# One indirect DMA at a time on GpSimd: a wait ahead of every scatter, gather and weight fetch

## The chip, the cores and the metric

The kernel runs on one core of one Trainium2 chip. The metric is the device time of one execution in microseconds (us). The engines are named as the profile names them: PE is TensorE, ACT is ScalarE, DVE is VectorE, POOL is GpSimd, SP is SyncE, which issues most of the plain DMAs.

## What is computed

Four layers. Each is a cross-attention of 1024 query tokens (128 wide, 16 heads of 8) over 6404 context tokens, followed by a mixture-of-experts FFN with 8 experts and the top 2 for each token. Layers 0, 1 and 3 use a softmax over the scores, layer 2 a sigmoid. Cut to what matters, in the notation of the reference:

```
scores = einsum('bhqd,bhkd->bhqk', q, k) / sqrt(8)      # 16 heads, 1024 x 6404
attn   = softmax(scores)                                # sigmoid in layer 2
ctx    = einsum('bhqk,bhkd->bhqd', attn, v); out = ctx @ Wo.T + bo
weights, idx = top_k(router(x), 2)                      # 8 experts
exp_x[e, slot] = x[token]                               # tokens sorted by expert
exp_out = expert FFN of exp_x;  y = sum of 2 weighted rows of exp_out for each token
```

## The kernel before, in words

The attention is cut into 32 phases: four layers, two halves ("units") of 512 queries each, four groups of four heads. A phase runs 51 key tiles. For each tile PE makes the scores (lines 1454 and 1458), ACT takes the exponential of two heads at once (`exp`, line 1639), and PE multiplies with the values (`av`, line 1473). Two pairs of PSUM banks hold scores, and six buffers (`RING`) hold the exponentials. Beside this DVE reduces score maxima for a later phase (line 1733) from `max` matmuls (line 1494).

The FFN of a unit runs inside the attention of the phases after it. There are ten FFN passes: one for each unit, and two for the two units of layer 1. Below they are counted 1 to 10: passes 1 and 2 are layer 0, 3 to 6 are layer 1, 7 and 8 are layer 2, 9 and 10 are layer 3. Pass 10 comes after all attention, with nothing beside it.

A pass has these steps:

- `scat`: POOL scatters 512 token rows twice into the DRAM buffer `xslot`, sorted by expert, as 8 indirect DMAs of 128 rows of 512 bytes (64 KB each). SP then loads `xslot` back (`xload`, 4 DMAs, line 2233), once the last scatter has landed.
- `win`, `wout`: for each of 15 slot tiles POOL fetches the weights of the tile's expert by an indirect DMA of 128 rows, one for the up and one for the down projection. The 30 fetches go through a ring of six buffers (`W_RING`), so that fetch i waits until the use of fetch i-6 is done. A `win` carries 196 to 264 KB. A `wout` carries 131 KB, but 262 KB in layer 2.
- PE turns the loaded tokens (`gT`, line 1568), makes the up projection (line 1578) and the down projection (line 1589). In layers 0 and 1 (but not in passes 5 and 6) and in pass 9 the gate is formed by three POOL operations for each tile (lines 2128, 2134 and 2137), in the other gated passes by DVE.
- SP writes the results to the DRAM buffer `yslot` (`yput`, line 2238, 4 DMAs). After the last one POOL gathers them for each token (`yget`, 8 indirect DMAs of 64 KB, in two groups c = 0 and 1), and DVE adds each group up when its four have landed (`ysum`, line 2013).

The order of instructions on every engine is fixed before the kernel is built, by a planner (`Plan`) that steps through a model of the engines with costs such as `scat=5.2`, `yget=5.2`, `win=1.3` (us of POOL for four scatters, four gathers, one fetch). Each engine then runs its own list in order and waits on semaphores. The change doesn't touch the planner or its costs, so the order on every engine stays as it is. POOL's list also holds the layer norms (lines 2059 to 2089), the splitting of keys (`ksplit`, 2155 to 2164), the query sums (`qadd`, 2144) and the filling of the query buffers (`fill`, 2040), among the DMAs.

The waits go through a small class. `own.wait_ge(name, n)` puts a wait on semaphore `name` reaching `n` ahead of the engine's next instruction, and leaves it out if the same or a higher count was already awaited there.

Of the kernel before, what the change touches and what calls it, by code (L numbers as in the profile page):

```python
# [52 lines left out]
DVE_SPLITS = 4  # L53
FIRST_SPLITS = 4
W_RING = 6
W_LEN = 516
H_RING = 4
GELUS = 3
# [238 lines left out]
def fetch_before(what, key):  # L297

    i = FETCHES.index((what, key))
    return weights_used(*FETCHES[i - W_RING]) if i >= W_RING else None  # L300

# [257 lines left out]
def last_steps():  # L559
# [12 lines left out]
              scat=5.2, yget=5.2, rexp=0.3),  # L572
# [659 lines left out]
def build(nc, A, out):  # L1232
    ctx = ExitStack()
    with ctx:
# [796 lines left out]
        def gpsimd(o):  # L2031
            own = Waiter(pool, sem)
            full = [P, QT, D]
            for s in o.of("POOL"):
                if s.what == "fill":
                    p, = s.key
# [4 lines left out]
                elif s.what == "bvadd":  # L2041
                    u, = s.key
# [5 lines left out]
                elif s.what == "boadd":  # L2048
                    u, = s.key
# [4 lines left out]
                elif s.what == "center":  # L2054
                    u, tag = s.key
# [4 lines left out]
                elif s.what == "square":  # L2060
                    u, tag = s.key
                    x = zs if tag[0] == "r" else xn
                    if tag == "r0":
                        own.wait_ge(*o.sem("zcopy", u))
                    elif tag == "r1":
                        own.wait_ge(*o.sem("ysum", u, 0, 1))
                    else:
                        own.wait_ge(*o.sem("center", u, tag))
                    pool.tensor_tensor(sq, x[:], x[:], ALU.mult).then_inc(sem["bgG"], 1)
                elif s.what == "var":  # L2070
                    eps = 1e-6 if s.key[1][0] == "r" else 1e-5
                    own.wait_ge(*o.sem("sumsq", *s.key))
                    pool.tensor_scalar(stat[:, 1, :], stat[:, 0, :], 1.0 / D, eps, ALU.mult, ALU.add).then_inc(sem["bgG"], 1)
                elif s.what == "rstd":
                    own.wait_ge(*o.sem("var", *s.key))
                    pool.tensor_tensor(stat[:, 3, :], stat[:, 1, :], minus_half[:], ALU.pow).then_inc(sem["bgG"], 1)
                elif s.what == "scale":
                    u, tag = s.key
                    x = zs if tag[0] == "r" else xn
                    own.wait_ge(*o.sem("rstd", u, tag))  # L2080
                    pool.tensor_tensor(xn[:], x[:], broadcast(stat[:, 3, :].unsqueeze(2), full), ALU.mult).then_inc(sem["bgG"], 1)
                elif s.what == "weight":
                    u, tag = s.key
                    own.wait_ge(*o.sem("wffn", 1))
                    own.wait_ge(*o.sem("scale", u, tag))
                    pool.tensor_tensor(xn[:], xn[:], broadcast(normw[:].unsqueeze(1), full), ALU.mult).then_inc(sem["bgG"], 1)
                elif s.what == "zcopy":
                    own.wait_ge(*o.sem("scale", *s.key, "f"))
                    pool.tensor_copy(zs[:], xn[:]).then_inc(sem["bgG"], 1)
                elif s.what == "zadd":  # L2090
                    u, = s.key
                    x = xs[:, tiles(u % 2), :]
                    own.wait_ge(*o.sem("ysum", u, last_pass(u), 1))
                    pool.tensor_tensor(x, x, zs[:], ALU.add).then_inc(sem["bgG"], 1)
                elif s.what == "scat":
                    u, lp, c = s.key
                    own.wait_ge(*o.sem("slotc", u, lp))
                    own.wait_ge(*(o.sem("weight", u, f"r{lp}") if unit(u)[0] == 1 else o.sem("scale", u, "f")))
                    if pass_before(u, lp):
                        for i in range(len(FOURS)):  # L2100
                            own.wait_ge(*o.sem("xload", *pass_before(u, lp), i))
                    for t in range(QT):
                        to = bass.IndirectOffsetOnAxis(ap=slot[:, QT * c + t:QT * c + t + 1], axis=0)
                        pool.indirect_dma_start(xslot, to, xn[:, t, :], None).then_inc(sem["d_scat"], 16)
                elif s.what in ("win", "wout"):
                    u, lp, j = s.key
                    w, f = o.wslot[s.what, s.key], FFN[unit(u)[0]]
                    n = 4 * f["fs"] + 4 * (unit(u)[0] == 3) if s.what == "win" else f["nk"] * D
                    own.wait_ge(*o.sem("slotd", u, lp))
                    if fetch_before(s.what, s.key):  # L2110
                        used, k = fetch_before(s.what, s.key)
                        own.wait_ge(*o.sem(used, *k))
                    at = bass.IndirectOffsetOnAxis(ap=widx[:, j:j + 1], axis=0)
                    pool.indirect_dma_start(W[:, w, 0:n], None, A[f"{s.what}{unit(u)[0]}"], at).then_inc(sem[f"d_w{w}"], 16)  # L2114
                elif s.what == "yget":
                    u, lp, c = s.key
                    own.wait_ge(*o.sem("slotc", u, lp))
                    own.wait_ge(*o.sem("yput", u, lp, len(FOURS) - 1))
                    for t in range(QT):
                        at = bass.IndirectOffsetOnAxis(ap=slot[:, QT * c + t:QT * c + t + 1], axis=0)  # L2120
                        pool.indirect_dma_start(y12[:, QT * c + t, :], None, yslot, at).then_inc(sem[f"d_yget{c}"], 16)
                elif s.what == "gatea":
                    u, lp, j = s.key
                    fs = FFN[unit(u)[0]]["fs"]
                    a, g = ag[0:fs, j % 2, 0:2 * P], ag[0:fs, j % 2, 2 * P:4 * P]
                    own.wait_ge(*o.sem("agc", u, lp, j))
                    own.wait_ge(*o.sem("tanh", u, lp, j))
                    pool.tensor_tensor(a, a, g, ALU.mult).then_inc(sem["bgG"], 1)
                elif s.what == "gateb":
                    u, lp, j = s.key  # L2130
                    fs = FFN[unit(u)[0]]["fs"]
                    t = tb[0:fs, j % 2, :]
                    own.wait_ge(*o.sem("tanh", u, lp, j))
                    pool.tensor_scalar(t, t, 1.0, None, ALU.add).then_inc(sem["bgG"], 1)
                    own.wait_ge(*o.sem("down", u, lp, j - H_RING))
                    pool.wait_ge(sem["bgG"], o.before("gateb", u, lp, j) + 1)
                    pool.tensor_tensor(hT[0:fs, j % H_RING, :], t, ag[0:fs, j % 2, 0:2 * P], ALU.mult).then_inc(sem["bgG"], 1)
                elif s.what == "rexp":
                    own.wait_ge(*o.sem("routeh", *s.key))
                    pool.tensor_tensor(t2[:], e_s[:], t1[:], ALU.pow).then_inc(sem["bgG"], 1)  # L2140
                elif s.what == "qadd":
                    u, g = s.key
                    own.wait_ge(*o.sem("qsplit", u, g))
                    pool.tensor_tensor(Qst[:, g, block(u % 2)], q32[:, g, :], q16[:, g, :], ALU.add).then_inc(sem["bgG"], 1)
                elif s.what == "ksplit":
                    l, n = s.key
                    c, pair = SPLITS[n]
                    hi, lo = halves(l, n)
                    w = CH if pair else chunk_of(c)
                    k = kb32[:, 0 if pair else c % 2, 0:w]  # L2150
                    before = o.before("ksplit", l, n)
                    own.wait_ge(*o.sem("kc", l, 2 * c + 1 if pair else c))
                    if pair:
                        own.wait_ge(*o.sem("ksplit", l, n - 1))
                        pool.tensor_tensor(k, k, kb32[:, 1, 0:w], ALU.subtract).then_inc(sem["bgG"], 1)
                        before += 1
                        pool.wait_ge(sem["bgG"], before)
                    if l:
                        own.wait_ge(*(o.sem("kput", l, n - 2) if n >= 2 else o.sem("kput", l - 1, len(SPLITS) - 1 - n)))
                    elif n >= FIRST_SPLITS:  # L2160
                        own.wait_ge(*o.sem("kput", 0, n - FIRST_SPLITS))
                    pool.tensor_copy(hi[:, 0:w], k).then_inc(sem["bgG"], 1)  # L2162
                    pool.wait_ge(sem["bgG"], before + 1)
                    pool.tensor_tensor(lo[:, 0:w], k, hi[:, 0:w], ALU.subtract).then_inc(sem["bgG"], 1)
# [346 lines left out]
        n = nc.values_load(mcount[0:1, 0:1], min_val=0, max_val=P)  # L2511
# [97 lines left out]
```

## Time and profile before

| | |
|---|---|
| median of 3 runs | 4157.28 us (4155.37 to 4157.85) |
| the profiled execution | 4142.94 us |
| its span, first to last instruction | 4137.4 us |
| outside the span | 5.5 us |
| busy share of the span | PE 92%, ACT 87%, DVE 71%, POOL 22% |
| mean granted PE clock | 0.94 of full speed |
| indirect DMAs (all on POOL) | 460 = 10 passes x (8 + 30 + 8) |
| bytes they move | 71.5 MB of 190.9 MB |

The busy share of PE is that of pipelined matmuls whose ends are modelled. It shows where PE has work, not that it is at its peak. POOL is busy for 22% of the span, and 447 of its 905 us are the issuing of the 460 indirect DMAs.

### The profile page before, as it was taken

What the parts mean: (1) busy time and instruction counts of PE and PEld (TensorE: products, weight loads), DVE (VectorE), ACT (ScalarE), POOL (GpSimd) and SP (SyncE); (2) the same over time, 40 slices, a digit from 0 to 9 for tenths busy, and PEclk for the clock granted to TensorE, in tenths of its full rate; (3) what the DMA queues carried; (4) which work ended last, traced back from release to release, by engine and by line L of the source; (5) the groups of instructions that cost most, each with busy time, mean ns of one, the idle gap of its engine ahead of it and who ended that gap; (6) DMA issues with size and microseconds to landing.
All of it is one profiled execution on the core that took longest, in us unless ns stands there. A gap on an engine that the chain in (4) does not pass through costs nothing.

```text
span 4137.4 us, 89007 instructions
## 1 busy us (share of the span) xinstructions
PE 3798.8 (92%) x36332; PEld 1174.3 (28%) x36332; DVE 2927.1 (71%) x6154; ACT 3586.9 (87%) x4076; POOL 904.9 (22%) x1004
## 2 busy tenths in 40 slices
PE   8899998999989999898999989899998999899993
PEld 2222222322223322333222323242222332222223
DVE  6899997988979989685560323229498588799803
ACT  4699998999989989786999778789998999889980
POOL 3000003221033221536101443330001110221114
PEclk7699999999999999998999989999999999999996
DMA  6211112110012111213000323220001210111003
GB/s 156 74 30 38 26 26 58 45 27 20 14 55 62 41 39 33 71 42 87 22 15 19 105 76 93 66 83 16 17 18 43 59 37 14 33 41 31 13 11 90
DMA packets 155581, 190.92 MB, mean 46 GB/s; under 512 B 34728, under 2 KB 110512, under 8 KB 155088
## 3 DMA queue, kind: packets, MB, share of 16 engines
q1 hardware_dynamic: 129648, 113.27, 10.7%
q0 software_dynamic: 24800, 71.53, 5.9%
q8 instruction: 287, 4.70, 0.5%
q14 instruction: 126, 1.03, 0.1%
q10 hardware_dynamic: 720, 0.40, 0.0%
HBM read 146.66 MB, written 39.40 MB: 45 GB/s over the span
## 4 chain that ended last, share of the span: by engine, by line
PE 49%; ACT 28%; issue 7%; DVE 6%; another core or an unknown queue 3%; POOL 2%; DMA 0%; ACTq 0%; POOLq 0%; DVEq 0%
PE av L1473 23%; ACT prob L1639 23%; PE scores L1458 13%; DVE mpart L1733 4%; ACT above L1648 3%; PE side L1494 3%; PE scores L1578 2%; PE side L1589 2%; DVE above L1737 1%; PE scores L1485 1%; PE side L1578 1%; PE scores L1616 1%; PE scores L1612 1%; POOL W L2114 1%
## 5 line engine op out<-in xcount | busy, mean ns | idle before, releaser
L1639 ACT ACTIVATE prob<-scores 128x1024 f32<-128x1024 f32 (+1 forms) x3100 | 2975.5, 1111 | 260.0 <-PE scores L1458 106.5
L1733 DVE TENSOR_REDUCE mpart<-side 128x1 f32<-128x512 f32 (+1 forms) x3648 | 2185.9, 656 | 298.6 <-PE side L1494 211.4
L1473 PE MATMUL av<-prob,VB 128*9 128x256 f32 (+1 forms) x10792 | 961.2, 432 | 0.5
L1473 PE MATMUL av<-prob,VA 128*9 128x256 f32 (+1 forms) x10624 | 953.1, 434 | 0.8 <-issue 0.2
L1458 PE MATMUL scores<-QP,KA 32*128 32x512 f16 x3070 | 606.3, 395 | 116.8 <-ACT prob L1639 60.6
L1458 PE MATMUL scores<-QP,KB 32*128 32x512 f16 x3068 | 601.6, 391 | 62.2 <-ACT prob L1639 36.9
L1494 PE MATMUL side<-KA,QP 32*128 32x512 f16 (+1 forms) x2144 | 602.8, 394 | 20.3 <-DVE mpart L1733 13.2
L1494 PE MATMUL side<-KB,QP 32*128 32x512 f16 (+1 forms) x2176 | 567.5, 383 | 18.9 <-DVE mpart L1733 13.4
L1737 DVE CUSTOM_DVE_ANT_0 above<-side,above 128x512 f32<-128x512 f32 x672 | 445.9, 685 | 73.8 <-PE side L1494 50.1
L1648 ACT ACTIVATE above<-scores 128x1024 f32<-128x1024 f32 x336 | 361.5, 1076 | 67.7 <-DVE mpart L1737 40.4
L1458 PEld LDWEIGHTS scores<-QP,KA 32*128 32x128 f16 x3070 | 143.8, 91 | 793.2 <-ACT prob L1639 580.2
L1458 PEld LDWEIGHTS scores<-QP,KB 32*128 32x128 f16 x3068 | 143.3, 91 | 723.5 <-ACT prob L1639 571.5
L1473 PEld LDWEIGHTS av<-prob,VB 128*9 128x9 f32 x10792 | 166.2, 89 | 328.3 <-issue 311.7
L1473 PEld LDWEIGHTS av<-prob,VA 128*9 128x9 f32 x10624 | 162.9, 89 | 319.7 <-issue 304.6
L2114 POOL DMA_INDIRECT W<-in_wout,widx x150 | 143.8, 958 | 484.3 <-PE side L1589 309.6
L2040 POOL COPY QP<-Qst 128x512 f16<-128x512 f16 x32 | 20.0, 626 | 979.5 <-PE scores L1454 846.8
L2114 POOL DMA_INDIRECT W<-in_win,widx x150 | 148.4, 989 | 315.1 <-PE scores L1578 110.5
L1494 PEld LDWEIGHTS side<-KA,QP 32*128 32x128 f16 x2144 | 152.1, 91 | 195.0 <-DVE mpart L1733 142.2
L1494 PEld LDWEIGHTS side<-KB,QP 32*128 32x128 f16 x2176 | 148.4, 91 | 116.5 <-DVE mpart L1733 74.0
L1639 ACT ACTIVATE prob<-side 128x1024 f32<-128x1024 f32 x132 | 155.5, 1178 | 17.7 <-remote 9.5
L2162 POOL CAST hi<-kb 128x512 f16<-128x512 f32 (+1 forms) x49 | 29.5, 602 | 587.0 <-ACT kb L1712 543.0
L2004 DVE COPY slots<-side 128x128 f32<-128x128 f32 x150 | 43.3, 289 | 158.7 <-PE side L1589 154.8
(232 smaller groups left out, 2556.5 us busy)
## 6 DMA issues: line engine op xcount, KB each, us to landing
KA<-kstacks SPq DMA_DIRECT2D x384, 48.0 KB
KB<-kstacks SPq DMA_DIRECT2D x384, 48.0 KB
kstacks<-hi SPq DMA_DIRECT2D x100, 128.0 KB
ctxc<-in_ctxT SPq DMA_DIRECT2D x36, 256.0 KB
slots<-xslot SPq DMA_DIRECT2D x30, 256.0 KB
yslot<-slots SPq DMA_DIRECT2D x30, 256.0 KB
gates<-in_mask SPq DMA_DIRECT2D x16, 400.2 KB, 3.5
kstacks<-lo SPq DMA_DIRECT2D x50, 128.0 KB
```

Source lines behind the costliest of these rows:

```text
L1458: last = pe.matmul(pair[:, j, :], K[p % 2][rows(h), kt * P:kt * P + P], QP[p % 3][rows(h), :], start=True, stop=True)
L1473: last = pe.matmul(AV[ROWS * h:ROWS * h + VC, cols], v, at, start=kt == 0, stop=kt == LAST)
L1485: last = pe.matmul(pair[:, j, :], QP[p % 3][rows(h), qt * P:(qt + 1) * P], K[p % 2][rows(h), difference(i)], start=True, stop=True)
L1494: pe.matmul(bank[:, 0:chunk_of(c)], QP[p % 3][rows(h), qt * P:(qt + 1) * P], K[p % 2][rows(h), chunk(c)], start=True, stop=True).then_inc( ...
L1578: last = pe.matmul(bank[0:fs, i * P:(i + 1) * P], W[:, w, i * fs:(i + 1) * fs], xgT[:, j * P:(j + 1) * P], start=True, stop=True)
L1589: last = pe.matmul(bank[:, 0:D], h[:, c * P:(c + 1) * P], W[0:fs, w, c * D:(c + 1) * D], start=c == 0, stop=c == nk - 1)
L1639: act.activation(dst, src, ACT.Exp if softmax(l) else ACT.Sigmoid, scale=SCALE).then_inc(sem["exp"], 1)
L1648: act.activation(above[:].rearrange("p a b -> p (a b)"), pair.rearrange("p a b -> p (a b)"), ACT.Relu).then_inc(sem["bgA"], 1)
L1733: dve.tensor_reduce(part, bank, AX.X, ALU.max).then_inc(sem["red"], 1)
L1737: dve.tensor_tensor_reduce(more, bank, more, 1.0, LEAST, ALU.add, ALU.max, part).then_inc(sem["red"], 1)
L2004: dve.tensor_copy(xg[:, j, :], bank_of(o, "down", u, lp, j)[:, 0:D]).then_inc(sem["bgV"], 1)
L2114: pool.indirect_dma_start(W[:, w, 0:n], None, A[f"{s.what}{unit(u)[0]}"], at).then_inc(sem[f"d_w{w}"], 16)
```

## The change

POOL remembers the semaphore and the count of the indirect DMA that it issued last. Before it issues the next one, it waits until that one has landed. Nothing else is edited: the same 460 DMAs are issued in the same places of POOL's list, with the same waits as before and at most one more each. The first indirect DMA has none before it.

```diff
+IN_FLIGHT = 1
...
         def gpsimd(o):
             own = Waiter(pool, sem)
             full = [P, QT, D]
+            under_way = deque()
+
+            def landed_before(name, n):
+
+                if len(under_way) == IN_FLIGHT:
+                    own.wait_ge(*under_way.popleft())
+                under_way.append((name, n))
+
...
                     for t in range(QT):
+                        landed_before("d_scat", o.before("scat", u, lp, c) + 16 * (t + 1))
                         to = bass.IndirectOffsetOnAxis(ap=slot[:, QT * c + t:QT * c + t + 1], axis=0)
                         pool.indirect_dma_start(xslot, to, xn[:, t, :], None).then_inc(sem["d_scat"], 16)
...
+                    landed_before(*o.sem(s.what, *s.key))
                     at = bass.IndirectOffsetOnAxis(ap=widx[:, j:j + 1], axis=0)
                     pool.indirect_dma_start(W[:, w, 0:n], None, A[f"{s.what}{unit(u)[0]}"], at).then_inc(sem[f"d_w{w}"], 16)
...
                     for t in range(QT):
+                        landed_before(f"d_yget{c}", o.before("yget", u, lp, c) + 16 * (t + 1))
                         at = bass.IndirectOffsetOnAxis(ap=slot[:, QT * c + t:QT * c + t + 1], axis=0)
                         pool.indirect_dma_start(y12[:, QT * c + t, :], None, yslot, at).then_inc(sem[f"d_yget{c}"], 16)
```

## Rows read from the trace of the kernel before

**Rows 1.** The page's chain that ended last, shares of the span by engine.

```profile
PE 49%; ACT 28%; issue 7%; DVE 6%; another core or an unknown queue 3%; POOL 2%; DMA 0%; ACTq 0%; POOLq 0%; DVEq 0%
```

**Rows 2.** Groups of POOL's instructions over the span: busy us, mean ns, idle before.

```profile
L2114 POOL DMA_INDIRECT W<-in_win,widx x150 | 148.4, 989 | 315.1 <-PE scores L1578 110.5 <-PE side L1578 90.7 <-DVE gates L1926 83.2
L2114 POOL DMA_INDIRECT W<-in_wout,widx x150 | 143.8, 958 | 484.3 <-PE side L1589 309.6 <-PE scores L1578 72.7 <-PE side L1578 49.7
L2104 POOL DMA_INDIRECT xslot<-xn,slot x80 | 78.5, 981 | 105.4 <-DVE slot L1892 83.6 <-issue 21.3 <-DVE r L1846 0.2
L2121 POOL DMA_INDIRECT y<-yslot,slot x80 | 76.4, 954 | 184.2 <-DMA yslot<-slots 162.8 <-issue 21.4
```

**Rows 3.** Timeline of POOL in pass 10: start us, us, engine, line.

```profile
4053.62 1.08 POOL L2104 DMA_INDIRECT xslot<-xn,slot  x1 [11.36 <-DVE slot L1892]
...
4062.65 0.97 POOL L2104 DMA_INDIRECT xslot<-xn,slot  x1 [0.30 <-issue]
4063.92 1.01 POOL L2114 DMA_INDIRECT W<-in_win,widx  x1 [0.30 <-issue]
...
4107.30 0.96 POOL L2114 DMA_INDIRECT W<-in_wout,widx  x1 [0.30 <-DVE slots L2004]
4117.82 0.95 POOL L2121 DMA_INDIRECT y<-yslot,slot  x1 [9.57 <-DMA yslot<-slots]
...
4126.64 0.95 POOL L2121 DMA_INDIRECT y<-yslot,slot  x1 [0.30 <-issue]
```

**Rows 4.** The chain in order of time, in pass 10: start us, us, what.

```profile
4062.65 2.25 DMA xslot<-xn,slot
...
4113.98 1.21 PE side L1589 x4
...
4126.64 2.57 DMA y<-yslot,slot
```

**Rows 5.** DMA traffic in 0.1 us slices: from 3219, from 3667, from 4115 us.

```profile
GB/s 0 0 0 0 0 0 0 0 0 0 0 0 0 0 0 0 0 0 0 0 0 0 82 205 41 82 82 246 451 287 532 389 225 287 184 0 61 82 123 205
...
GB/s 0 0 0 0 0 0 0 0 0 0 0 0 0 0 0 0 0 287 287 82 410 246 0 0 0 0 0 0 0 0 0 0 0 0 0 0 0 0 0 0
...
GB/s 0 0 0 0 0 0 0 0 0 0 0 0 0 0 159 292 307 282 302 282 251 92 0 0 0 0 0 0 0 0 0 0 0 0 0 0 0 0 0 0
```

**Rows 6.** Timeline of POOL: the two fetches behind rows 5.

```profile
3219.48 0.95 POOL L2114 DMA_INDIRECT W<-in_win,widx  x1 [16.24 <-PE side L1578]
...
3667.06 0.95 POOL L2114 DMA_INDIRECT W<-in_wout,widx  x1 [10.61 <-PE side L1589]
```

**Rows 7.** Timeline of POOL: first scatter and first gather of passes 4, 5, 7.

```profile
1857.99 1.08 POOL L2104 DMA_INDIRECT xslot<-xn,slot  x1 [16.63 <-DVE slot L1892]
...
1972.04 1.04 POOL L2121 DMA_INDIRECT y<-yslot,slot  x1 [6.48 <-DMA yslot<-slots]
...
2289.55 1.12 POOL L2104 DMA_INDIRECT xslot<-xn,slot  x1 [0.17 <-DVE widx L1900]
...
2401.15 0.95 POOL L2121 DMA_INDIRECT y<-yslot,slot  x1 [20.47 <-DMA yslot<-slots]
...
2648.89 1.10 POOL L2104 DMA_INDIRECT xslot<-xn,slot  x1 [0.18 <-POOL t L2140]
...
2753.65 0.98 POOL L2121 DMA_INDIRECT y<-yslot,slot  x1 [13.93 <-DMA yslot<-slots]
```

**Rows 8.** Timeline of POOL: one tile's cycle in pass 4.

```profile
1922.42 1.04 POOL L2114 DMA_INDIRECT W<-in_win,widx  x1 [0.15 <-issue]
1923.77 0.96 POOL L2114 DMA_INDIRECT W<-in_wout,widx  x1 [0.30 <-issue]
...
1927.28 1.04 POOL L2114 DMA_INDIRECT W<-in_win,widx  x1 [0.15 <-issue]
```

**Rows 9.** Waits of the whole span: us in total, times, longest us.

```profile
ACT prob L1639 <- remote: 115.1, 31, 6.8
...
DVE xs L2013 <- DMA y<-yslot,slot: 30.0, 5, 8.6
...
DVE zs L2013 <- DMA y<-yslot,slot: 28.1, 6, 11.8
```

**Rows 10.** Timeline of ACT while pass 4 scatters and makes its first fetches.

```profile
1866.54 1.02 ACT L1639 ACTIVATE prob<-scores 128x1024 f32<-128x1024 f32 x1 [3.27 <-remote]
1870.84 1.02 ACT L1639 ACTIVATE prob<-scores 128x1024 f32<-128x1024 f32 x1 [3.27 <-remote]
1877.89 2.85 ACT L1639 ACTIVATE prob<-scores 128x1024 f32<-128x1024 f32 x3 [6.03 <-remote]
```

## The prediction

> **What bounds the kernel now.** I read the chain that ended last first: PE and ACT hold 77% of it, POOL 2% [rows 1]. So the kernel goes at the pace of the loop of scores, exponentials and values, and POOL matters only where that loop waits for it. Then I read POOL's groups: 460 indirect DMAs, each about 0.97 us of issuing, with long idle before many of them [rows 2]. Last came the timelines of single passes, since the value of a wait has to be read where the DMAs stand close together. In pass 10 they stand at 1.27 us from start to start (4062.65 to 4063.92), and nothing runs beside that pass [rows 3].
>
> **What one DMA takes from start to the next start, once they may not overlap.** The trace doesn't hold a POOL that waits for its own DMA, so I build it from three pieces.
>
> Landing: SP was released by a scatter 2.25 us after its start, DVE by a gather after 2.57 [rows 4]. A `win` that starts at 3219.48 with POOL idle around it has traffic up to about 3222.4, so 2.9 us. A `wout` that starts at 3667.06 has it up to 3669.2, so 2.1 us [rows 5, 6].
>
> Seeing it: the last `yput` has traffic up to about 4117.2, and POOL's first gather, which waits for it, starts at 4117.82 [rows 3, 5]. That is 0.6 us. I add 0.7 to a `win` and 0.8 to a `wout`, with 0.1 to 0.2 us for the increment behind the last data. The scatter's 2.25 and the gather's 2.57 hold SP's and DVE's own seeing it already. For POOL I add an estimated 0.25 and 0.15, since its 0.6 is long for the small traffic that ended it.
>
> The periods that I take: scatter 2.5, gather 2.7, `win` 3.6, `wout` 2.9 us, so 6.5 for a tile's two fetches against 2.5 now. The lower bound leaves out what I added: 2.25, 2.57, 2.9 and 2.1, so 5.0 for a tile. The upper bound puts another 0.3 on each, so 7.1.
>
> A scatter of only 64 KB takes 2.25 us to be seen [rows 4], so most of the time of these DMAs does not depend on their size. The Trainium skill (DMA: Bandwidth & Descriptors, "Anatomy of one DMA — SWDGE (gpsimd) path") has about 2.0 us fixed plus bytes over 436 GB/s, and says that the fixed part is mostly the receipt of the write, so that only overlap can hide it, which speaks against this change. As an estimate from that page a `win` of 264 KB would take 2.6 us and a `wout` of 131 KB 2.3, so a tile with the waking of 0.6 on each 6.1 instead of 6.5, and the exposed sum below would be 6 us less. The scatter's row agrees with its fixed part.
>
> **The change part by part: pass 10, with nothing to hide it.** The seven scatters behind the first cost 7 x (2.5 - 1.27) = 8.6 us. The first `win` waits for the last scatter, another 1.2. It starts at 4063.92 + 9.8 = 4073.7. From there POOL issues 30 fetches one by one, 15 x 6.5 = 97.5 us, and the last is there 0.6 before that sum, at 4170.6. The ring of six never holds it back, since a fetch is now slower than its use. The `xload` (released at the same moment as the first `win`) and the gates are inside this time. The last down projection, which starts at 4113.98 now [rows 4], starts at 4170.7, that is 56.7 later. Then seven gathers behind the first cost 7 x (2.7 - 1.26) = 10.1. Sum for pass 10: **+67 us** (bounds: 15 x 5.0 and the bare landings give about +40, the upper ones about +80).
>
> **Passes 3 to 7, dense inside attention.** A pass can't be shorter than its queue: 8 x 2.5 for scatters, 15 tiles of fetches, and about 4 us from the last fetch's landing to the first gather. In passes 3 and 4 a tile on POOL takes 4.86 us now, two fetches and three gate operations [rows 8]. The gates start behind the `wout` issue and run beside its flight, so the cycle becomes 3.6 for `win` + 1.0 + 2.5 (gates) + 0.2 = 7.3 us. Pass 4: 20 + 109.5 + 4 = 133.5 against 114.0 now, +19. Pass 5: 20 + 97.5 + 4 = 121.5 against 111.6, +10. Pass 7, whose `wout` is as large as a `win`: 20 + 15 x 7.1 + 4 = 130.5 against 104.8, +26 [rows 7]. Passes 3 and 6 come out at +5 and +4 by the same sum. Together 64 us, if POOL's DMAs never stood idle.
>
> They do, since the ring lets a fetch start only when an earlier tile is used, and the planned order draws tiles together and apart. I put every POOL row at the later of its old distance from its releaser and the landing of the DMA before, and shifted everything behind a late weight or gate. That gives 115 us for the same five passes. Each of these waits stands in PE's list with scores behind it, and ACT waits for those. Two score pairs already made absorb part: I take **+85 us** (64 to 115).
>
> **Gathers inside attention.** DVE waits for a gather 11 times now, 58 us in all [rows 9], so in about half of the passes the gathers have no slack. There each pass's second `ysum` comes 10 us later. In passes 4 to 6 and 9 DVE has few maxima to reduce then, but the norms and the next projection hang on it. Five passes x 10 us, half of it absorbed: **+25 us** (0 to 50).
>
> **Gates and other work behind the waits on POOL** in passes 1, 2, 8 and 9: fetches stand far apart there and the previous one has landed. `ksplit`, `fill` and `qadd` stand behind the scatters of a pass for at most 10 us more. SP's key loads behind `xload` are delayed by as much, but go two phases ahead. I take **+10 us** (0 to 20).
>
> **What speaks for a gain.** While a pass issues its 14 DMAs back to back, ACT stands still for reasons the profile can't name ("remote"): in pass 4 for 3.27, 3.27 and 6.03 us, and 115.1 us over the span [rows 9, 10]. The chain has 3% of it [rows 1]. Between, where fetches come in pairs every 4.9 us in pass 4 [rows 8], it names no such wait. If single DMAs don't cause it, up to 115 us come back. But then PE reaches the turning of the loaded tokens some 12 us earlier in each pass, while the scatters end 9 us later and the prefetched weights later still. So the same time is waited a little further on. I leave **-10 us** (0 to -60).
>
> **Sum.** 67 + 85 + 25 + 10 - 10 = +177. Against the profiled execution 4142.9 + 177 = 4320; the median of the runs is 14 us above that execution, and I take it along: 4157.3 + 177 = 4334, given as **4335 us**.
>
> **The rivals.**
> - *Only pass 10 pays.* Score pairs and slack hide the passes inside attention, and their stalls give a little back. For it: the mean idle of POOL before a fetch is over 2.5 us [rows 2]. Against it: pass 4's cycle shows no idle at all [rows 8]. 4157 + 67 + about 20 = 4245. Chance 0.14.
> - *The waits pass through in full.* 67 + 115 + 50 + 20 = +252, and a PE that stops more often has a lower granted clock for a while. 4157 + 252 + 15 = 4425. Chance 0.2.
> - *Faster: the bursts' standstills go and nothing takes their place.* -115 against +67, so it wins once all waits inside attention cost less than 48 us, which is under the floor of 64. With them at 30: 4140. Chance 0.05.
> - *The waits don't bind.* That needs a landing within 1.27 us of the start, and the shortest in the rows is 2.1. Or the order of POOL leaves the earlier DMA always landed. Chance 0.02, about 4157.
>
> My forecast has 0.59, with its own range of 4280 to 4390. The range over the cases is 4235 to 4425. It takes in most of the first rival and half of the second. A measurement of this kernel tells about 0.2% (8 us) from no change. So faster 0.05, same 0.02, slower 0.93.
>
> **What would show it.** In the trace after, scatters start 2.5 us apart and gathers 2.7, and pass 10's fetches go in pairs of 6.5 us. Pass 10 from first scatter to end grows from 84 to about 151 us. New waits appear for PE at lines 1578 and 1589 on the weight DMAs, most in passes 3 to 7. ACT's nameless waits shrink well below 115 us. The prediction falls if POOL sees a landing much faster or slower than 0.6 us (each 0.1 us is 4.4 us in pass 10 alone and about as much again in passes 3 to 7), or if the nameless waits go on at one DMA at a time.

## The result and the profile after

| | before | after |
|---|---|---|
| median of the runs on one chip | 4156.3 us | 4494.8 us |
| lowest to highest | 4152.7 to 4157.9 | 4486.4 to 4498.8 |
| ratio, 95% interval | | 1.081 (1.080 to 1.082) |
| span of the profiled execution | 4137.4 us | 4493.1 us |
| mean granted TensorE clock | 0.940 | 0.905 |

The kernel became 8.1% slower, by 338 us. The direction was forecast, the size was not: 4335 us was expected, and 4494.8 lies above the range's end of 4425. Line numbers of the kernel after are one higher than before up to the GpSimd part, where scatters are L2114, fetches L2125, gathers L2133 and the three gate operations L2140, L2146 and L2149.

The page's busy row (PEld is PE's weight loads, x the number of instructions) and its chain that ended last, of the kernel after:

```profile
PE 3887.1 (87%) x36332; PEld 1234.7 (27%) x36332; DVE 2926.9 (65%) x6154; ACT 3586.9 (80%) x4076; POOL 901.6 (20%) x1004
...
PE 38%; ACT 21%; DMA 19%; issue 9%; DVE 7%; POOL 3%; SPq 0%; POOLq 0%; ACTq 0%; DVEq 0%
PE av L1474 18%; ACT prob L1640 17%; PE scores L1459 10%; DMA W<-in_win,widx 7%; DMA xslot<-xn,slot 4%; DVE mpart L1734 4%; DMA y<-yslot,slot 4%; DMA W<-in_wout,widx 3%; PE side L1495 2%; ACT above L1649 2%; PE side L1590 1%; PE scores L1579 1%; DVE above L1738 1%; PE scores L1486 1%; PE side L1579 1%
```

No engine has more work: ACT is busy for 3586.9 us and POOL for about 900, as before. PE's same 36332 matmuls are busy for 3887.1 us where it was 3798.8, at the lower mean clock. What is new is DMA with 19% of the chain, where it had 0% [rows 1]: 19% of 4493 is some 850 us in which the end of the kernel waits for a DMA in flight, nearly always an indirect one. Part of that time went to PE and ACT before, so it is not the loss itself. The "another core or an unknown queue" share of 3% is gone.

The waits that answer to the change, whole span of the kernel after (us in total, times, longest):

```profile
POOL W L2125 <- DMA W<-in_win,widx: 316.5, 96, 5.1
...
POOL W L2125 <- DMA W<-in_wout,widx: 174.4, 66, 4.0
...
POOL y L2133 <- DMA y<-yslot,slot: 135.1, 70, 3.2
...
POOL xslot L2114 <- DMA xslot<-xn,slot: 123.4, 70, 3.3
...
PE side L1590 <- POOL gates L2149: 115.2, 28, 15.5
...
PE side L1569 <- DMA slots<-xslot: 94.0, 10, 17.1
```

The first four are the change itself. All 70 scatters and 70 gathers that have one of their own kind just ahead wait for it, and for 162 fetches (96 + 66) the landing of the fetch before is what ends their wait. The last two are who pays inside attention: PE stands before its down projections for the gates, which POOL computes behind a fetch that waits (2.5 us over the span before), and ten times for the loaded tokens that it turns, which come after the last scatter (8.3 us before). The nameless waits of ACT, 115.1 us before [rows 9], are gone: no such row is left for ACT or DVE.

Pass 10 on POOL's timeline, kernel after:

```profile
4322.78 1.08 POOL L2114 DMA_INDIRECT xslot<-xn,slot  x1 [11.36 <-DVE slot L1893]
4325.39 0.96 POOL L2114 DMA_INDIRECT xslot<-xn,slot  x1 [1.54 <-DMA xslot<-xn,slot]
...
4344.10 1.01 POOL L2125 DMA_INDIRECT W<-in_win,widx  x1 [2.11 <-DMA xslot<-xn,slot]
...
4364.22 0.95 POOL L2125 DMA_INDIRECT W<-in_win,widx  x1 [2.50 <-DMA W<-in_wout,widx]
4368.27 0.95 POOL L2125 DMA_INDIRECT W<-in_wout,widx  x1 [3.10 <-DMA W<-in_win,widx]
4371.79 0.95 POOL L2125 DMA_INDIRECT W<-in_win,widx  x1 [2.57 <-DMA W<-in_wout,widx]
...
4462.56 0.95 POOL L2133 DMA_INDIRECT y<-yslot,slot  x1 [5.70 <-DMA yslot<-slots]
4465.26 0.95 POOL L2133 DMA_INDIRECT y<-yslot,slot  x1 [1.75 <-DMA y<-yslot,slot]
...
4482.26 0.95 POOL L2133 DMA_INDIRECT y<-yslot,slot  x1 [1.80 <-DMA y<-yslot,slot]
```

Against [rows 3]: a scatter takes 2.50 us where it took 1.27 (most of the steps; the first is 2.61), a gather 2.70 where it took 1.26. Both are what was predicted. But a `win` now takes 4.05 us to the next start and a `wout` 3.52, so a tile takes 7.57 where 6.5 was predicted. Pass 10 lasts from 4322.8 to 4493.1, 170.3 us, where it lasted 83.8.

Where the two profiled spans part, read from the start of each pass's first scatter:

| stretch | before | after | more |
|---|---|---|---|
| up to the first scatter | 662.2 | 668.2 | 5.9 |
| passes 1 and 2 | 1021.8 | 1050.2 | 28.4 |
| passes 3 to 7 | 1501.6 | 1730.7 | 229.1 |
| passes 8 and 9 | 867.9 | 873.7 | 5.8 |
| pass 10 | 83.8 | 170.3 | 86.5 |

The sum is 355.7, the difference of the two spans. (The medians differ by 338: the profiled execution of before is 13 us under its median, that of after 3 us over.) So two thirds of the loss are in passes 3 to 7, where the forecast had +85 for the waits and parts of the +25 and the -10.

### The profile page after: what moved, and what is told of

Read it like the earlier page. It is cut to its first block, busy times and chain, and to the rows that moved or that the text cites. A ratio compares the mean times of both kernels' runs of the same rounds, so it can differ in the third digit from the quotient of the medians.

```text
span 4493.1 us, 89301 instructions
## 1 busy us (share of the span) xinstructions
PE 3887.1 (87%) x36332; PEld 1234.7 (27%) x36332; DVE 2926.9 (65%) x6154; ACT 3586.9 (80%) x4076; POOL 901.6 (20%) x1004
## 4 chain that ended last, share of the span: by engine, by line
PE 38%; ACT 21%; DMA 19%; issue 9%; DVE 7%; POOL 3%; SPq 0%; POOLq 0%; ACTq 0%; DVEq 0%
PE av L1474 18%; ACT prob L1640 17%; PE scores L1459 10%; DMA W<-in_win,widx 7%; DMA xslot<-xn,slot 4%; DVE mpart L1734 4%; DMA y<-yslot,slot 4%; DMA W<-in_wout,widx 3%; PE side L1495 2%; ACT above L1649 2%; PE side L1590 1%; PE scores L1579 1%; DVE above L1738 1%; PE scores L1486 1%; PE side L1579 1%
## 5 line engine op out<-in xcount | busy, mean ns | idle before, releaser
L1590 PE MATMUL side<-W,gates 128*128 128x128 f32 (+1 forms) x720 | 141.0, 335 | 171.6 <-POOL gates L2149 115.2
L2125 POOL DMA_INDIRECT W<-in_wout,widx x150 | 143.2, 955 | 610.8 <-DMA W<-in_win,widx 257.0
L2125 POOL DMA_INDIRECT W<-in_win,widx x150 | 147.8, 985 | 472.6 <-DMA W<-in_wout,widx 153.3
L1579 PE MATMUL scores<-slots,W 128*128 128x128 f32 (+1 forms) x832 | 147.3, 334 | 76.6 <-DMA W<-in_win,widx 71.2
```

The costliest lines, as they stand in the source:

```text
L1579: last = pe.matmul(bank[0:fs, i * P:(i + 1) * P], W[:, w, i * fs:(i + 1) * fs], xgT[:, j * P:(j + 1) * P], start=True, stop=True)
L1590: last = pe.matmul(bank[:, 0:D], h[:, c * P:(c + 1) * P], W[0:fs, w, c * D:(c + 1) * D], start=c == 0, stop=c == nk - 1)
```

## The experiments

Every kernel below was measured beside the kernel before on the same chip, and a gain or loss is taken against that median: 4151.9 us for experiments 1 to 4, 4136.2 for 5 to 7, 4142.0 for 8 to 10 and 4141.0 for 11 and 12. Where a kernel differs from the kernel after only by where the landing wait stands, the three calls of `landed_before` are the change's own. "Inside attention" is passes 1 to 9.

**1. The landing wait ahead of the fetch's other waits.** In the kernel after, POOL first waits for the ring's slot and then for the landing. Here it is the other way round; at most one indirect DMA is in flight, as before.

```
                 elif s.what in ("win", "wout"):
                     ...
+                    landed_before(*o.sem(s.what, *s.key))
                     ...
                     if fetch_before(s.what, s.key):
                         used, k = fetch_before(s.what, s.key)
                         own.wait_ge(*o.sem(used, *k))
-                    landed_before(*o.sem(s.what, *s.key))
```

> The changed kernel, but ahead of a weight fetch the wait for the DMA before stands first and the waits of before (on the slots, on the buffer's last use) come after it. Nothing else. The trace of the changed kernel shows that a fetch starts 1.1 us after the DMA before has landed, a scatter or gather only 0.6; in a fetch the landing is awaited by an instruction of its own and another wait sits on the DMA. Theory A (that second step of 0.5 us on each fetch, paid in full in the dense passes, is the larger part of what the prediction missed): the fetch starts 0.6 us after the landing, pass 10 gets some 15 us shorter, and the whole about 4400 us (4385 to 4425). Theory B (the missing time comes from something else, such as a PE at a lower clock, or other work of POOL that stands behind the waits): only a little is gained, 4465 to 4490. If the order in the list doesn't matter for which wait sits on the DMA: as the changed kernel, 4495.

Measured: 4405.4 us, ratio 1.060 (1.058 to 1.062), 89 us less than the kernel after; each against its own kernel before, +253 instead of +338, so 85 less. POOL's timeline in pass 10 of this kernel:

```profile
4281.44 0.96 POOL L2125 DMA_INDIRECT W<-in_win,widx  x1 [4.58 <-DMA W<-in_win,widx]
4284.97 0.95 POOL L2125 DMA_INDIRECT W<-in_wout,widx  x1 [2.57 <-DMA W<-in_win,widx]
4287.98 0.95 POOL L2125 DMA_INDIRECT W<-in_win,widx  x1 [2.06 <-DMA W<-in_wout,widx]
4291.48 0.95 POOL L2125 DMA_INDIRECT W<-in_wout,widx  x1 [2.55 <-DMA W<-in_win,widx]
```

A `wout` takes 3.01 us and a `win` 3.50, so 6.5 for a tile: the predicted period, and theory A's. The half microsecond that each fetch costs more in the kernel after is shown by its chain in order of time:

```profile
4340.76 0.27 issue
4341.03 2.24 DMA xslot<-xn,slot
4343.27 0.02 issue
4343.29 0.04 POOLq L1213
4343.34 0.76 issue
4344.10 5.25 DMA W<-in_win,widx
```

Before a scatter, 0.27 us pass between the end of the awaited DMA and the start of the next. Before the fetch there is a piece at L1213, a wait instruction of its own, and then 0.76 us. Most fetches of this pass have two semaphores to wait for. In the kernel after, the separate instruction holds the landing, and the DMA with its other wait starts 0.72 to 0.76 us behind it. In experiment 1 the DMA itself carries the landing, and the second wait costs nothing: in its timeline above, the `wout` of 4284.97 has only the landing to wait for and starts 3.53 us after its `win`, while that of 4291.48 has both waits and starts 3.50 us after.

The order of two waits that must both be met is worth 85 to 89 us here.

**2. Only pass 10**: the landing waits under `if u == 7`.

```
                     for t in range(QT):
-                        landed_before("d_scat", ...)
+                        if u == 7:
+                            landed_before("d_scat", ...)
...
-                    landed_before(*o.sem(s.what, *s.key))
+                    if u == 7:
+                        landed_before(*o.sem(s.what, *s.key))
...    (the gathers alike)
```

> The waits of the change only in pass 10, the one with no attention beside it. Passes 1 to 9 as before. Theory A (pass 10 pays by its own queue): 4157 + 86 = 4243 (the growth of pass 10 in the trace of the changed kernel). Theory B (part of those 86 us was brought along from the passes before): about 4157 + 67 = 4224. Either way the rest up to 4495, some 250 us, is then that of the passes inside attention.

Measured: 4248.2 us, ratio 1.023 (1.021 to 1.025), +96 us. In its profile the pass lasts 170.5 us, the same as in the kernel after. Stretches of time, the columns being length, busy time of PE, its weight loads, DVE, ACT and POOL with their instructions, granted clock, DMA share and GB/s; first the kernel after in its pass 4 up to the first gathers and in pass 10:

```profile
1938.00:2095.00 157.00, 108.62 (x864) 49.91 (x860) 62.40 (x143) 83.38 (x107) 71.81 (x83) 0.77 0.22 61
4322.80:4493.10 170.30, 56.02 (x207) 45.50 (x207) 31.30 (x82) 9.11 (x20) 44.03 (x46) 0.50 0.20 55
```

then the kernel before, up to its first gather of pass 4 and in pass 10:

```profile
1858.00:1972.00 114.00, 96.76 (x852) 41.52 (x849) 61.36 (x141) 82.30 (x107) 72.04 (x83) 0.87 0.29 84
4053.60:4137.40 83.80, 34.25 (x207) 30.32 (x207) 30.91 (x82) 8.89 (x20) 44.22 (x46) 0.68 0.39 111
```

In pass 10 PE's same 207 matmuls take 56.0 us instead of 34.3, at a granted clock of 0.50, the lower level of 1.2 GHz, for the whole pass; it had 0.68 before. The pass moves 55 GB/s where it moved 111: neither the work of an engine nor the traffic sets its pace, but the landing of one DMA after the other and POOL's seeing of it.

**3. Only the scatters, 4. only the gathers** inside attention. The diff is that of experiment 2 with `u < 7`, for one kind, and without the other two calls.

> Only the scatters wait for the DMA before, in passes 1 to 9; fetches and gathers as before. Theory A (scatters that overlap hold up PE's signals to ACT, scatters one at a time don't, and a later first tile is hidden in the slack before the turning of tokens): a gain of 20 to 35 us, so about 4128, and ACT's nameless waits in the first 10 us of each burst are gone. Theory B (the standstills come with any indirect DMA, or with the first fetches, which stay back to back): no gain, 4150 to 4175.

> Only the gathers wait for the DMA before, in passes 1 to 9. Theory A (each wait is paid in full where DVE already waits for the gathers, passes 4 to 6 and 9, less the standstills that go): about +40 us, 4198. Theory B (half of it is absorbed and the standstills go all the same): within 10 us of 4157.

Scatters alone: 4113.3 us, ratio 0.990 (0.988 to 0.992), 39 us **faster** than the kernel before. Gathers alone: 4166.2, ratio 1.003 (1.001 to 1.004), 14 us slower. ACT's timeline while pass 4 scatters and makes its first fetches, scatters alone:

```profile
1849.57 6.52 ACT L1640 ACTIVATE prob<-scores 128x1024 f32<-128x1024 f32 x7
1855.92 1.09 ACT L1649 ACTIVATE above<-scores 128x1024 f32<-128x1024 f32 x1
1856.83 6.60 ACT L1640 ACTIVATE prob<-scores 128x1024 f32<-128x1024 f32 x7
1872.36 0.60 ACT L1677 ACTIVATE slots<-side 128x512 f32<-128x512 f32 x1 [8.93 <-PE side L1569]
```

As theory A had it, the three standstills of [rows 10] are gone, the exponentials run through, and then ACT waits 8.9 us for PE, which turns the late tokens. That is the give-back that the prediction described. Counted by when the same exponential starts in both kernels, ACT gains some 14 us over the burst of a pass (11 to 16), and some 10 of these (9 to 12) go again a little later. The gathers land between the theories: A had them at +40, and their waits are partly covered by the standstills that they end: ACT's nameless waits fall from 115.1 to 89.5 us, and none is left at the gathers. Two things were not foreseen. The standstills went from the first fetches too, though these still run back to back here: all that is left of ACT's nameless waits inside attention stands at the gathers, which are free. And the gain, 39 us, is above theory A's 20 to 35, since not all is given back.

**5 to 7. Rests instead of waits, and fetches alone.** Experiment 5 waits for the landing only three times in a pass, before the fifth scatter, before the first fetch and before the fifth gather. Experiment 6 has the second of these rests alone. All other indirect DMAs follow one another freely, as in the kernel before, and pass 10 has no rest. Experiment 7 has the full wait on every fetch inside attention and on nothing else.

```
-            def landed_before(name, n):
+            def landed_before(name, n, rest):
 
-                if len(under_way) == IN_FLIGHT:
+                if rest:
                     own.wait_ge(*under_way.popleft())
+                under_way.clear()
                 under_way.append((name, n))
...
-    landed_before("d_scat", ...)
+    landed_before("d_scat", ..., u < 7 and c == 1 and t == 0)
...
-    landed_before(*o.sem(s.what, *s.key))
+    landed_before(*o.sem(s.what, *s.key), u < 7 and s.what == "win" and j == 0)
...    (the fifth gather as the fifth scatter)
```

> The kernel before with three waits in each of passes 1 to 9: POOL waits until the DMA before has landed ahead of the fifth scatter, ahead of the first weight fetch and ahead of the fifth gather. So it still issues back to back, but in runs of four, four, six and four, four. Pass 10 has none. Theory A (the standstills of ACT build up over a run of more than four DMAs): nearly all of their 142 us in passes 1 to 9 go, each rest costs some 1.4 us that is mostly hidden, and the time is 4030 to 4080. Theory B (they come with any two scatters or gathers that overlap): they stay, 4145 to 4175.

> As the run with three rests, but with one alone, ahead of the first weight fetch of passes 1 to 9: runs of eight scatters and of six fetches. Theory A (a run's length makes the standstill): the scatters keep theirs (28 us in the kernel before), the first fetches lose most of their 71 us, and the time is 4085 to 4120. Theory B (overlapping scatters make them): the fetches' standstills stay too, 4140 to 4165.

> Only the weight fetches wait for the DMA before, in passes 1 to 9; scatters and gathers overlap as before. Theory A (the fetches are paid as a replay of the rows gives it with 1.1 us from landing to the next start and nothing absorbed): 4152 + 118 = 4270, and with the scatters and gathers of the other runs (-39 and +14) that leaves over 100 us of the change's 338 as made by the parts together, since later scatters make each fetch later. Theory B (the parts only add up): 338 - 96 + 39 - 14 = +267, so 4419.

Measured, each near what theory A gives: three rests 4042.7 us, ratio 0.978 (0.976 to 0.980), -93 us; one rest 4102.7, ratio 0.992 (0.990 to 0.994), -33 us; fetches alone 4265.1, ratio 1.031 (1.028 to 1.033), +129 us. ACT's nameless wait with three rests:

```profile
ACT prob L1640 <- remote: 10.0, 7, 2.5
```

So runs of four indirect DMAs, and one of six, with a rest between them leave a tenth of the 115.1 us of [rows 9], and a rest costs little. Most of what ACT still waits stands at the run of six.

**8. Scatters and fetches together, 9. rests after every two.** Experiment 8 has the full wait on scatters and fetches inside attention, with free gathers. Experiment 9 is experiment 5 with nine rests a pass: three among the scatters, three in the first six fetches, three among the gathers.

> Scatters and weight fetches wait for the DMA before, in passes 1 to 9; gathers overlap as before. Alone the scatters gave -39 us, the fetches +129. Theory A (late scatters take away the head start that the first fetches had, so the two together cost far more than apart; the replay gives +200): 4140 + 200 to 240 = 4340 to 4380. Theory B (the parts add): 4140 + 90 = 4230, and the missing part of the change's 338 us hangs on the gathers.

> As the run with three rests a pass (4042.7 us beside 4136.2), with rests after every second scatter and gather and ahead of the first, third and fifth fetch (27 DMAs' rests in each pass become 3 + 3 + 3, against 3 in all). Theory A (standstills build up with the run's length, of which that run still has 43 us): they fall below 10 us, each extra rest of 1.4 us is mostly hidden, 4010 to 4040. Theory B (the rests themselves now set the first tile and the sums of the gathers): 4045 to 4075.

Measured: together 4381.9 us, ratio 1.058 (1.056 to 1.061), +240 us, which is theory A's, just above its range. Alone the two gave -39 and +129, together +90, so 150 us come only from having both. The parts then add up: 240 here, 96 for pass 10 and 14 for the gathers are 350, against 338 measured for the whole change. Rests after every two: 4062.4, ratio 0.981 (0.979 to 0.984), -80 us. It leaves still less nameless waiting than three rests a pass (its ACT row is 3.7 us), yet it gains 14 us less than three rests, as theory B has it: the rests themselves begin to cost. In pass 4's order (`win`, `win`, `wout`, `win`) its rests among the fetches stand ahead of the first, third and fourth, not of the fifth as the expectation says.

**10 to 12. A pause in place of the wait.** Here POOL does no waiting for a landing at all. At the three places of experiment 5 it makes one useless operation on 128x4 elements instead: in experiment 10 a power of 1.04 us, in experiment 11 a multiplication of 0.27 us. Experiment 12 is experiment 10 with one more pause, ahead of the third `win` of a pass.

```
-                if len(under_way) == IN_FLIGHT:
-                    own.wait_ge(*under_way.popleft())
+                if rest:
+                    own.wait_ge("idle", len(idles))
+                    pool.tensor_tensor(idle[:], e_s[:, :, 0], minus_half[:], ALU.pow).then_inc(sem["idle"], 1)
+                    idles.append(name)
...
(11)                pool.tensor_scalar(idle[:], minus_half[:], 1.0, None, ALU.mult).then_inc(sem["idle"], 1)
...
(12) landed_before(*o.sem(s.what, *s.key), u < 7 and s.what == "win" and j in (0, 2))
```

> As the run with three rests a pass, but instead of waiting for the landing POOL works on something useless for about 1.0 us at the same three places (a power of four columns). Theory A (it is the pause in the stream of DMAs that lets the signals through): as that run, 4030 to 4065. Theory B (it takes a moment in which none is in flight, which this pause doesn't give after a DMA that takes 1.9 us or more to land): near the kernel before, 4110 to 4140.

> As the run with three pauses a pass (4035.5 us beside 4142.0), but the useless operation is a multiplication of four columns, some 0.2 us instead of 1.0. The DMAs around a pause then start about 1.45 us apart instead of 2.2, less than the 1.9 us that a scatter takes to land, so there is no moment with none in flight. Theory A (such a moment is needed, or the pause must be long): the standstills come back, and the time is 4110 to 4145. Theory B (any other instruction between the DMAs will do): 4025 to 4050.

> As the run with three pauses a pass, with one more ahead of the third win fetch, so that the first six fetches are split as well. Theory A (standstills grow with the run's length, and six is still too long): some 10 of their remaining 57 us go, 4020 to 4035. Theory B (a pause costs as much as it gives by now): 4035 to 4050.

Measured: long pause 4035.5 us, ratio 0.975 (0.973 to 0.977), -107 us; short pause 4131.5, ratio 0.998 (0.996 to 0.9995), -10 us; four long pauses 4012.1, ratio 0.968 (0.965 to 0.972), **-129 us**, the fastest kernel of this study and better than both of its theories (4020 to 4050). Experiments 10 and 11 came out as their theories A. POOL's timeline in pass 4 with four pauses:

```profile
1815.95 0.96 POOL L2119 DMA_INDIRECT xslot<-xn,slot  x1 [0.31 <-issue]
1816.93 1.04 POOL L2043 TENSOR_TENSOR idle<-e_s,minus_half 128x4 f32<-128x4 f32 x1
1818.17 1.03 POOL L2119 DMA_INDIRECT xslot<-xn,slot  x1 [0.20 <-POOL idle L2043]
```

and with three short ones:

```profile
1863.25 0.97 POOL L2119 DMA_INDIRECT xslot<-xn,slot  x1 [0.30 <-issue]
1864.26 0.27 POOL L2043 TENSOR_SCALAR idle<-minus_half 128x4 f32<-128x4 f32 x1
1864.71 1.05 POOL L2119 DMA_INDIRECT xslot<-xn,slot  x1 [0.18 <-POOL idle L2043]
```

The long pause puts 2.22 us between two starts, the short one 1.46. What is left of ACT's nameless wait, first with four long pauses, then with three short ones:

```profile
ACT prob L1641 <- remote: 7.9, 5, 2.3
```

```profile
ACT prob L1641 <- remote: 107.1, 35, 4.7
```

So a break of some length in the stream is needed; an instruction of another kind alone does not do it. By the chain in experiment 1's section a scatter is in flight for 2.24 us, about as long as the 2.22 between the two starts, so the long pause may just let the one before it end, contrary to what was expected of it. Whether the length of the break or an empty moment is what counts, these two kernels do not tell apart.

## Why the prediction was wrong

**The method of the periods was right for scatters and gathers.** 2.5 and 2.7 us were predicted and measured, and the fixed part of a DMA does carry these periods. The Trainium skill (DMA: Bandwidth & Descriptors, "Anatomy of one DMA — SWDGE (gpsimd) path") has the fixed part dominated by completion, not by setup; that only overlap can hide it is the prediction's own conclusion. Pass 10 agrees in so far as the landings, and not the 0.96 us of issuing, set its steps: its length doubled with the same work on every engine. The estimate of 6.1 us for a tile made from that page was below the 6.5 of experiment 1 and the 7.6 of the kernel after: the estimates from its formula were 2.6 us for a `win` to land and 2.3 for a `wout`, and in pass 10 they took about 3.3 and 2.7.

**First failed step: "`win` 3.6, `wout` 2.9 us, so 6.5 for a tile's two fetches", with an upper bound of 7.1.** It measured 7.6. The mis-sized piece is POOL's seeing of the landing, taken as 0.6 us from the first gather of pass 10. A fetch with two waits in the order of the change adds 0.5 us to it. Experiment 1 undoes exactly this, restores 6.5 and gives 85 us back. Of the 161 us by which the sum of +177 fell short, this is more than half. In pass 10 it is 14.1 us: from the first fetch to the first gather 118.5 us in the kernel after and 104.4 in experiment 1.

**Second failed step: "I take +85 us (64 to 115)" for passes 3 to 7.** They grew by 229 us, and even the 115 with nothing absorbed is far below that. Both ends of the range were too small.

The floor of 64 counts from a pass's first scatter to its first gather. By the timelines that stretch grew by 44, 42, 38, 30 and 50 us in the five passes, 204 together, where +5, +19, +10, +4 and +26 were predicted. Pass 4, kernel after:

```profile
1938.53 1.08 POOL L2114 DMA_INDIRECT xslot<-xn,slot  x1 [18.30 <-DVE slot L1893]
...
1961.29 1.01 POOL L2125 DMA_INDIRECT W<-in_win,widx  x1 [2.09 <-DMA xslot<-xn,slot]
...
2075.69 1.04 POOL L2125 DMA_INDIRECT W<-in_wout,widx  x1 [0.30 <-issue]
...
2095.02 1.04 POOL L2133 DMA_INDIRECT y<-yslot,slot  x1 [6.53 <-DMA yslot<-slots]
```

The scatters take 22.8 us (20 predicted), and from the first fetch to the first gather it is 133.7 (109.5 + 4 predicted). The last 19.3 of these lie behind the start of the last fetch, where the prediction has the rest of that tile's cycle and "about 4 us", some 8 together. That term was mis-sized from the start: before the change the same stretch is 20.3 us in pass 4 and 30.7 in pass 3.

Experiments 7 and 8 tell the rest. The fetch part of a pass, from its first fetch to its first gather, grew in passes 3 to 7 by 31, 30, 26, 17 and 36 us, although nothing is computed more. With fetches alone (experiment 7) it grew by nearly the same, 31, 28, 25, 18 and 33. So the fetches by themselves put these passes at POOL's pace. What the scatters add is that nothing takes their delay back. In passes 1 to 9 of experiment 3 the stretches from the first scatter to the first fetch are 92 us longer in all, but the fetch parts become 134 shorter. In experiment 8 these stretches are 110 us longer, and the fetch parts are as long as in experiment 7 (3 us less in all), although the standstills are gone from them. That difference is the 150 us of having both. It lies also in passes 1, 2 and 9, whose later fetches stand far apart; why their fetch parts don't shrink any more stays open.

That POOL sets the pace of a dense pass shows in pass 4's cycle, POOL's timeline of the kernel after:

```profile
2005.21 1.04 POOL L2125 DMA_INDIRECT W<-in_win,widx  x1 [0.15 <-issue]
2009.27 0.95 POOL L2125 DMA_INDIRECT W<-in_wout,widx  x1 [3.02 <-ACT gates L1689]
...
2012.78 1.04 POOL L2125 DMA_INDIRECT W<-in_win,widx  x1 [0.17 <-issue]
2017.13 0.95 POOL L2125 DMA_INDIRECT W<-in_wout,widx  x1 [3.32 <-DMA W<-in_win,widx]
...
2020.62 1.04 POOL L2125 DMA_INDIRECT W<-in_win,widx  x1 [0.15 <-issue]
```

7.6 to 7.8 us from `win` to `win`, against 4.86 [rows 8] and 7.3 predicted. POOL has no idle time left there but the landings, so it passes every delay on, and the discount from 115 to 85 had no ground. I made the replay of the prediction again after the result, with nothing absorbed anywhere: with POOL's seeing as I had taken it, it gives about +239 for the whole change; with 0.5 us more on each fetch, +327. Measured are +338. That is arithmetic made afterwards, which no run shows; what the order of the waits and the late scatters cost is shown by experiments 1 and 8. How much of the loss is PE's lower clock is not separated from them.

**Pass 10: +67 forecast, +86.5 in the profile, +96 by experiment 2.** 14.1 of the difference are the fetches' half microseconds. The rest is small: scatters 21.3 us to the first fetch instead of 20.1, gathers 19.7 for seven steps instead of 18.9, and one step of 5.5 us (4344.10 to 4349.61), where the second `win` waits for the first. That is 1.5 us more than a usual one. Some 2 us more of the fetch part are left unassigned.

**Gathers: +25 forecast, +14 measured net** (experiment 4). The prediction's idea that they cost in about half of the passes is not contradicted, but the experiment measures the cost together with the standstills beside the gathers.

**The standstills: -10 forecast (0 to -60).** They go, as the rival said, and the reason that they bring little was right in kind: with scatters alone some 10 of the 14 us gained in a pass are given back at the turned tokens. With every wait in place the gain doesn't show, since POOL's queue sets the length of the dense passes: experiment 8 has no standstill in its fetch parts, and they are no shorter than those of experiment 7. The rival "faster" had the right mechanism at the wrong place. Ending the standstills is worth up to 129 us (experiment 12), but a break after every four DMAs or so does it, and the wait on each is not needed.

**The rival that came nearest** was "the waits pass through in full", at 4425. It had a chance of 0.2, and is still 70 us short. Its clock term of +15 was about right in kind: pass 4 ran at 0.77 instead of 0.87.

## What to carry to other kernels

The indirect DMAs here land 2.2 us (64 KB) to 3.3 us (264 KB) after their start, most of it without regard to size, and POOL can start one every 1.27 us. A limit of one in flight costs the difference each time. Price it as landing plus seeing, and discount nothing where the queue of that engine already has no idle in its cycle. Where an instruction has two waits, state last the one that is met first: here the other order cost 0.5 us on a fetch and 85 us in all. If other engines show nameless waits while long runs of indirect DMAs are issued, break the runs into fours with a short rest between, and measure; don't serialise them.

## What the runs showed of the hardware that was not expected

- Long unbroken runs of indirect DMAs on GpSimd hold up ACT and DVE. The kernel before has 14 in a row at 1.27 us each, and ACT's exponentials then stand for up to 6.8 us at a time, 115.1 us in all [rows 9]. All of ACT's nameless waits stand in or just behind such a run, the scatters with the first six fetches or the eight gathers. A break that puts 2.2 us between two starts, after every three or four DMAs, ends nearly all of it (7.9 us left in experiment 12); a break that widens one step to 1.46 us does not (107.1 left in experiment 11). With scatters one at a time the first six fetches of a pass ran free of standstills too, although they were unbroken (experiment 3), while eight scatters in a row held ACT up by themselves (experiment 6, with a rest behind them). What in the chip is behind it stays open: these traces name no releaser.
- The gain of four pauses, 129 us, is more than ACT's 115.1. DVE's maxima had nameless waits too in the kernel before, and PE's clock rose from 0.940 to 0.960. The waits of the kernel before:

```profile
DVE mpart L1733 <- remote: 64.9, 15, 6.5
...
ACT above L1648 <- remote: 19.3, 4, 7.5
```

- A wait instruction of its own ahead of a DMA that also waits costs 0.75 us from its end to the DMA's start when it holds the wait that is met last. A DMA that carries that wait itself starts 0.27 us after the landing is done.
